# Four groups' attention logits as four products into four quarters of the partitions

## The chip, the cores and the metric

One core of a Trainium2 chip runs the whole program. Its engines are PE (TensorE, with weight loads shown apart as PEld), DVE (VectorE), ACT (ScalarE), POOL (GpSimd) and SP (SyncE, which issues DMAs here). The metric is the device time of one launch in microseconds; the median of three runs of the kernel before is 2103.58 us (2101.95 to 2106.63).

## The reference

Four graph layers run on 3125 nodes with 128 features and 103125 directed edges sorted by destination. Only the fourth, a graph attention layer with 8 heads of 16 channels, is touched:

```python
m = jax.nn.leaky_relu(x_l[src] + x_r[dst] + e, NEG_SLOPE)
alpha = jnp.einsum('ehc,hc->eh', m, att)
amax = jax.ops.segment_max(alpha, dst, num_segments=n)
expa = jnp.exp(alpha - amax[dst])
denom = jax.ops.segment_sum(expa, dst, num_segments=n)
a = expa / (denom[dst] + 1e-16)
out = jax.ops.segment_sum(x_l[src] * a[:, :, None], dst, num_segments=n)
```

Every edge gets one logit per head; the softmax runs over the edges of one destination, which lie side by side.

## The kernel before

The edges are cut into 214 groups of 512. Groups form batches (`batches`): 24 of eight groups, one of six, and four of four at the end. `schedule` lays the work out in 222 slots t, the same on every engine. Each engine's program is written out by hand in that order and meets the others at semaphores; two groups alternate in the banks z_banks, and two batches in the banks 2 and 3 (logits) and 4 and 5 (turned weights).

POOL gathers the source rows of a group with four indirect DMAs (L2203) into a ring; for group g it waits until group g - 6 has been joined. SP loads edge features (L2165), index rows (L2170), and one slot before a batch is over, two tiles `new` that mark where destinations change (L2179), each broadcast over the heads.

PE does in slot t: `join(t)`, four transposes of 128 columns (L2230) that add the gathered rows to the group's bank; `head_sums` (L2241), the logits of group t - 2, of the batch's last group in slot `over` together with the one before; `begin(t + 1)`, six bf16 products (L2221) with the one-hot tile `hot`, and the product with the edge features (L2224); then, if a batch ended 1, 2 or 5 slots ago, `turn_ends` (L2249), `turn_carries` (L2257) or `turn_weights` (L2268, L2271); last `sum_rows` (L2291), eight records for the group that is due, some 14 slots behind, and for two groups in the slots from 198 on. `over` is the first group behind a batch.

A group has 8 lines (heads) of logits. `head_sums` multiplies the 128 bent rows with a window of `att_heads`, a matrix that is zero but for eight columns, so that the product adds to lines 8c to 8c + 7 of the batch's bank and adds zero to the batch's other lines. A full batch fills 64 partitions, and its bank's upper 64 hold what `turn_ends` and `turn_carries` write.

ACT does `keep_ends` (slot over + 1: the ends of the lines, L2324), `fill` (near one-hots, L2345 and L2348), `slope` (L2330: z times 0.2 into one of three buffers `bent`, once head_sums of the group three before has run) and `exponentials` (L2334). DVE does `weigh` (L2461), `add` (L2481), `bend` (L2388: the larger of z and bent), `one_hots` (L2384), and in the slots over, over + 2, over + 3 and over + 4 `scan_alone` (L2395, two running maxima along the lines), `scan_ends` (L2408, L2417, L2418), `scan_all` and `below_top`. After the last slot a feed-forward part runs for 60 us.

Of the kernel before, what the change touches and what calls it, by code (L numbers as in the profile page):

```python
# [10 lines left out]
ALU = mybir.AluOpType  # L11
# [1942 lines left out]
RING = 24  # L1954

# [41 lines left out]
class Batch:  # L1997


    def __init__(self, i, first, n):  # L2000
        self.i, self.first, self.n = i, first, n
        self.over, self.two, self.lines = first + n, i % 2, n * HEADS
# [29 lines left out]
def attention(k, x, h, xr, w_e, acc, rows, own, loops, tables, row_parts):  # L2032
# [39 lines left out]
    def new_rows(b):  # L2072
        return 16 * 2 * sum(a.two == b.two and a.i <= b.i for a in plan)
    with ExitStack() as scope:
# [6 lines left out]
        bent = sb("bent", [P, 3, 4 * P])  # L2081
# [25 lines left out]
        split = k.flag("x_r_split")  # L2107
        z_banks, sum_banks = (k.bank[0], k.bank[1]), (k.bank[6], k.bank[7])
        assert 8 * LINES == 512 and 2 * LINES == P
# [15 lines left out]
        def alphas_of(b):  # L2125
            return bank_of(b)[0:b.lines, :]

        def by_head(j, b):

            return k.e_new[j][b.first:b.over, :].rearrange("c (o e) -> c o e", o=1).to_broadcast([b.n, HEADS, 4 * P])  # L2130
# [7 lines left out]
        def turned_of(u):  # L2138

            b = batch_of(u)  # L2140
            return weight_bank(b).rearrange("p (q v c h) -> p q v c h", q=2, v=4, h=HEADS)[:, :, :, u - b.first, :]

        def ends_of(b, j):
            return bank_of(b)[LINES:LINES + 1, j * P:j * P + b.lines]

        def carries_of(b):
            return bank_of(b)[LINES:LINES + b.lines, 2 * P:2 * P + 2]

        with k.nc.Block() as block:
            @block.sync  # L2150
            def _(e):
                e.wait_ge(loaded.sem, loaded.at(here))
                pair = Registers(k, ENGINE.SP, regs[0:1, 0, :], 2 * groups, s.pairs)
# [54 lines left out]
            def _(e):  # L2208
# [25 lines left out]
                def head_sums(g):  # L2234
                    b = batch_of(g)
                    c = g - b.first
                    low = LINES - HEADS - c * HEADS
                    e.wait_ge(leaky.sem, leaky.at(g + 1))
                    if c == 0 and b.i >= 2:
                        e.wait_ge(less.sem, less.at(3 * (b.i - 2) + 1))  # L2240
                    e.matmul(alphas_of(b), k.att_heads[:, low:low + b.lines], bent[:, g % 3, :],  # L2241
                             start=c == 0, stop=c == b.n - 1).then_inc(*alphas.up())

                def turn_ends(b):
                    if b.i:
                        e.wait_ge(lines_kept.sem, lines_kept.at(4 * b.i))
                    for j, at in enumerate((4 * P - 1, 0)):
                        e.wait_ge(trials.sem, trials.at(2 * b.i + j + 1))
                        e.matmul(ends_of(b, j), trial[0:b.lines, b.two, j, at:at + 1], k.ident[0:b.lines, 0:b.lines],  # L2249
                                 start=True, stop=True).then_inc(*lines_here.up())  # L2250

                def turn_carries(b):
                    if b.i:
                        e.wait_ge(tops.sem, tops.at(3 * b.i))
                    e.wait_ge(chained.sem, chained.at(4 * b.i + 3))
                    for j in range(2):
                        e.matmul(carries_of(b)[:, j:j + 1], taken[:, j, 0:b.lines], k.ident[0:1, 0:1],  # L2257
                                 start=True, stop=True).then_inc(*carries_here.up())

                def turn_weights(b):  # L2260
                    if b.i >= 2:
                        e.wait_ge(weighted.sem, weighted.at(plan[b.i - 2].over))
                        e.wait_ge(filled.sem, filled.at(plan[b.i - 2].over))
# [3 lines left out]
                    for j in range(4):  # L2267
                        e.transpose(bank[:, j * LINES:j * LINES + b.lines], trial[0:b.lines, b.two, 1, j * P:(j + 1) * P],  # L2268
                                    k.ident[0:b.lines, 0:b.lines]).then_inc(*back.up())
                    for j in range(4, 8):  # L2270
                        e.transpose(bank[:, j * LINES:j * LINES + b.lines], last[0:b.lines, b.two, (j - 4) * P:(j - 3) * P],  # L2271
                                    k.ident[0:b.lines, 0:b.lines]).then_inc(*back.up())
# [24 lines left out]
                for t in range(len(due)):  # L2297
                    if t < groups:
                        join(t)
                    for g in summed_in(t):  # L2300
                        head_sums(g)
# [10 lines left out]
            def _(e):  # L2312
                def keep_ends(b):

                    if b.i:
                        e.wait_ge(chained.sem, chained.at(4 * b.i))
                    for j in range(2):
# [6 lines left out]
                        e.activation(to, ends_of(b, j).rearrange("p (c h) -> p h c", h=HEADS), ACT.Copy).then_inc(*lines_kept.up())  # L2324

                def slope(g):
                    e.wait_ge(joined.sem, joined.at(g + 1))
                    if g >= 3:
                        e.wait_ge(alphas.sem, alphas.at(g - 2))
                    e.activation(bent[:, g % 3, :], z_banks[g % 2], ACT.Copy, scale=NEG_SLOPE).then_inc(*sloped.up())  # L2330

                def exponentials(b):
                    e.wait_ge(less.sem, less.at(3 * b.i + 1))
                    e.activation(trial[0:b.lines, b.two, 1, :], trial[0:b.lines, b.two, 1, :], ACT.Exp).then_inc(*exps.up())  # L2334
# [31 lines left out]
            def _(e):  # L2366
                e.memset(acc[:, :, :], 0.0).then_inc(*v.up())
# [18 lines left out]
                def bend(g):  # L2386
                    e.wait_ge(sloped.sem, sloped.at(g + 1))
                    e.tensor_tensor(bent[:, g % 3, :], z_banks[g % 2], bent[:, g % 3, :], ALU.max).then_inc(*leaky.up())  # L2388

                def scan(b, j, initial):  # L2390

                    to, at, what = trial[0:b.lines, b.two, j, :], new[0:b.lines, b.two, j, :], alphas_of(b)
# [4 lines left out]
                def scan_alone(b):  # L2397
                    e.wait_ge(alphas.sem, alphas.at(b.over))
# [6 lines left out]
                def scan_ends(b):  # L2405

                    e.wait_ge(lines_kept.sem, lines_kept.at(4 * b.i + 4))
# [4 lines left out]
                    e.wait_ge(chained.sem, chained.at(4 * b.i + 1))  # L2412
                    for j in range(2):
# [3 lines left out]
                        e.tensor_copy(taken[:, j, 0:b.lines].rearrange("p (c h) -> p h c", h=HEADS), what).then_inc(*chained.up())  # L2417
                    e.tensor_copy(line[:, 0, :, 0], chain[:, 0, :, b.n]).then_inc(*chained.up())  # L2418

                def scan_all(b):  # L2420
                    e.wait_ge(carries_here.sem, carries_here.at(2 * b.i + 2))
                    e.tensor_copy(carry[0:b.lines, :], carries_of(b)).then_inc(*v.up())
# [3 lines left out]
                    for j in range(2):  # L2426
                        scan(b, j, carry[0:b.lines, j:j + 1]).then_inc(*tops.up())

                def below_top(b):
                    top = trial[0:b.lines, b.two, 0, :]  # L2430
                    e.wait_ge(tops.sem, tops.at(3 * b.i + 2))
                    e.tensor_tensor(top, top, trial[0:b.lines, b.two, 1, :], ALU.max).then_inc(*tops.up())
                    e.wait_ge(tops.sem, tops.at(3 * b.i + 3))
                    e.tensor_tensor(trial[0:b.lines, b.two, 1, :], alphas_of(b), top, ALU.subtract).then_inc(*less.up())
                    e.tensor_tensor(fall[:, b.two, 0:1], carry[0:HEADS, 0:1], trial[0:HEADS, b.two, 0, 0:1], ALU.subtract).then_inc(*v.up())
                    t = v.n
                    e.scalar_tensor_tensor(last[0:b.lines, b.two, :], new[0:b.lines, b.two, 1, :], 0.0, top,
# [423 lines left out]
```

## Time and profile before

| | before |
|---|---|
| median of three runs | 2103.58 us |
| the profiled execution | 2101.65 us |
| its span, first to last instruction | 2099.9 us |
| PE busy | 1844.3 us (88%) |
| DVE busy | 1374.1 us (65%) |
| ACT busy | 1035.4 us (49%) |
| POOL busy | 845.8 us (40%) |
| mean granted clock of TensorE | 0.883 |

The attention stage takes the stretch from 848 to 2040 us of the span. "Busy" is the time in which an instruction of that engine runs; matmuls are pipelined, so the distance from one start to the next says more than a record's length. Every fp32 product is two records, one for each pass.

### The profile page before, as it was taken

The page shows a single profiled execution, that of the slowest core. Times are in us where ns is not written, and L with a number is a line of the kernel's source. Part 1 is how long each engine was busy: PE and PEld are TensorE (multiplying, and loading weights), DVE is VectorE, ACT ScalarE, POOL GpSimd, SP SyncE. Part 2 cuts the span into 40 slices and gives each one's busy share as a digit, 9 for nine tenths or more (in the row PEclk, how much of TensorE's full clock was granted, in tenths as well). Part 3 has the DMA queues.
Part 4 walks back from the last instruction along what each step waited for, and adds up shares of the span by engine and source line. Part 5 has one row for each costly group of instructions (what it writes and reads, how often), then busy time and mean ns, then how long its engine had stood idle before and what let it go on. Part 6 is the DMA issues. An engine that isn't in the chain of part 4 may idle for free. (4 is left out here: it accounts for less than half of the span.)

```text
span 2099.9 us, 35427 instructions
## 1 busy us (share of the span) xinstructions
PE 1844.3 (88%) x10749; PEld 1210.3 (58%) x10749; DVE 1374.1 (65%) x3215; ACT 1035.4 (49%) x2285; POOL 845.8 (40%) x884
## 2 busy tenths in 40 slices
PE   5677789997999998789899999999998999898856
PEld 2567765556888875335555555555555555555545
DVE  6999967774533335676666666666666666667775
ACT  0688877753642345124544455444545454543325
POOL 2000000001000000677777777777777777776200
PEclk9555569998999999779999999999999999998877
DMA  3100000001520001333333333333333333332111
GB/s 97 43 2 2 2 9 1 0 20 41 150 79 1 6 2 38 93 89 92 96 93 94 95 94 95 93 94 96 92 92 92 93 91 92 93 92 82 35 36 31
DMA packets 132535, 133.24 MB, mean 63 GB/s; under 512 B 29097, under 2 KB 102402, under 8 KB 132354
## 3 DMA queue, kind: packets, MB, share of 16 engines
q1 hardware_dynamic: 104578, 73.76, 12.1%
q0 software_dynamic: 27776, 57.20, 11.0%
q8 instruction: 96, 1.57, 0.3%
q14 instruction: 85, 0.70, 0.1%
HBM read 126.05 MB, written 4.82 MB: 62 GB/s over the span
## 5 line engine op out<-in xcount | busy, mean ns | idle before, releaser
L2203 POOL DMA_INDIRECT rows<-x_l,src x856 | 822.4, 961 | 307.1 <-issue 250.2
L2330 ACT ACTIVATE bent<-psum 128x512 f32<-128x512 f32 x214 | 126.8, 592 | 379.2 <-PE psum L2230 378.5
L2291 PEld LDWEIGHTS psum<-both,node_hot 128*128 128x128 f32 x1712 | 247.5, 209 | 83.2 <-issue 72.6
L2291 PE MATMUL psum<-both,node_hot 128*128 128x144 f32 x1712 | 293.5, 322 | 0.0
L2388 DVE TENSOR_TENSOR bent<-psum,bent 128x512 f32<-128x512 f32 x214 | 147.5, 689 | 193.0 <-ACT bent L2330 192.8
L2345 ACT ACTIVATE apart<-iota,rel 128x128 bf16<-128x128 f32 x796 | 252.9, 388 | 8.9 <-PE psum L2291 8.9
L2221 PEld LDWEIGHTS psum<-hot,x_r_parts 128*128 x1284 | 115.0, 99 | 232.6 <-issue 217.1
L2224 PE MATMUL psum<-edges,w_e 32*128 32x512 f32 x428 | 247.4, 658 | 0.0
L2241 PE MATMUL psum<-bent,att_heads 128*64 128x512 f32 (+2 forms) x428 | 242.3, 661 | 0.0
L2221 PE MATMUL psum<-hot,x_r_parts 128*128 128x256 bf16 x1284 | 186.6, 282 | 49.4 <-DVE hot L2384 48.6
L2481 DVE TENSOR_TENSOR acc<-acc,psum 128x144 f32 x428 | 128.7, 301 | 134.1 <-PE psum L2291 96.4
L1299 PE MATMUL psum<-halves,counts 128*128 128x257 f16 (+1 forms) x1725 | 197.0, 276 | 8.4 <-DVE tmp L1499 4.2
L823 ACT ACTIVATE counts<-psum x179 | 179.8, 1004 | 46.5 <-PE psum L797 22.3
L1184 POOL TENSOR_TENSOR ht<-ht,mix_rows 128x512 f32<-128x512 f32 (+1 forms) x7 | 7.8, 1149 | 458.6 <-ACT mix_rows L1225 458.6
L1299 PEld LDWEIGHTS psum<-halves,counts 128*128 128x128 f16 (+1 forms) x1725 | 170.6, 99 | 34.9 <-DVE tmp L1499 4.5
L797 PE MATMUL psum<-keys,x 128*128 128x125 f16 x1431 | 164.5, 300 | 0.0
L2230 PE MATMUL psum<-ident,rows 128*128 128x128 f32 x856 | 145.1, 297 | 10.7 <-DMA rows<-x_l,src 10.6
L2461 DVE TENSOR_TENSOR both<-rows,psum 128x512 f32<-128x512 f32 x214 | 142.8, 667 | 2.3 <-PE psum L2271 2.1
L797 PEld LDWEIGHTS psum<-keys,x 128*128 128x128 f16 x1431 | 135.3, 135 | 0.0
L973 PE MATMUL psum<-att,nodes 128*128 128x391 f32 x400 | 131.9, 491 | 0.0
L2348 ACT ACTIVATE node_hot<-apart 128x512 f32<-128x512 bf16 (+1 forms) x214 | 128.4, 600 | 6.8
L2230 PEld LDWEIGHTS psum<-ident,rows 128*128 128x128 f32 x856 | 114.6, 155 | 26.4 <-DMA rows<-x_l,src 22.0
(343 smaller groups left out, 2393.9 us busy)
## 6 DMA issues: line engine op xcount, KB each, us to landing
rel_row<-e_rel_rows SPq DMA_DIRECT2D x107, 256.0 KB
edges<-edge_t SPq DMA_DIRECT2D x428, 32.0 KB
rows<-x_l,src POOLq DMA_INDIRECT x856
edge_part<-edge_t SPq DMA_DIRECT2D x40, 320.0 KB, 3.1
ht<-x SPq DMA_DIRECT2D x6, 256.0 KB, 2.8
new<-e_new_before SPq DMA_DIRECT2D x24, 64.0 KB
new<-e_new_behind SPq DMA_DIRECT2D x24, 64.0 KB
x_l<-rows SPq DMA_DIRECT2D x4, 320.0 KB
```

The costliest lines, as they stand in the source:

```text
L797: last = e.matmul(to[i - j * STRIDE], lows[hot], keys[hot], start=False, stop=True, skip_group_check=True)
L823: e.activation(to, of, ACT.Copy).then_inc(*copied.up())
L1299: last = e.matmul(ps, counts[:, i, b * P:b * P + rows], halves[:, i, :], start=i == 0, stop=i == s.nb - 1)
L2203: e.indirect_dma_start(rows[:, g % ring, j * ROW:(j + 1) * ROW], None, k.xl, bass.IndirectOffsetOnAxis(ap=src[:, at:at + 1], axis=0)).then ...
L2221: e.matmul(z[:, half], row_parts.parts[:, bass.ds(blocks[j], 1), q, :].rearrange("p o f -> p (o f)"), hot[:, two, half], start=j + q == 0, ...
L2224: e.matmul(z, w_e[:, :], edges[:, g % edge_slots, :], start=False, stop=False).then_inc(*products.up())
L2230: final = e.matmul(z[:, j * P:(j + 1) * P], rows_at(g)[:, j * P:(j + 1) * P], k.ident[:, :], start=False, stop=j == 3, is_transpose=True)
L2241: e.matmul(alphas_of(b), k.att_heads[:, low:low + b.lines], bent[:, g % 3, :], start=c == 0, stop=c == b.n - 1).then_inc(*alphas.up())
L2291: final = e.matmul(to, near_hot[:, at, j, :], both[:, at, j, :], start=j % 2 == 0, stop=j % 2 == 1)
L2345: e.activation(apart[:, u % 2, j, :], iota[:, :], ACT.Abs, bias=rel[:, 4 * u + j:4 * u + j + 1], scale=-1.0).then_inc(*far.up())
L2388: e.tensor_tensor(bent[:, g % 3, :], z_banks[g % 2], bent[:, g % 3, :], ALU.max).then_inc(*leaky.up())
L2461: e.tensor_tensor(both[:, at, :, 0:D].rearrange("p v (h c) -> p v h c", c=CH), rows_at(u).rearrange("p (v h c) -> p v h c", v=4, h=HEADS), ...
```

## The change

The logits of up to four groups of a batch (a quad) are made in one visit. Each group's product has 32 columns of `att_heads` and writes its own quarter of the partitions, 32c' to 32c' + 31 for the group's place c' in the quad; the batch's second quad adds to lines 8 to 15 of each quarter. So a batch's lines are spread over all 128 partitions, half of which stay zero or unused. Quads of a full batch are made in slots first + 5 and over. From that follow the rest: six buffers `bent` (BENT = 6) instead of three; tiles `trial`, `last`, `carry` and `taken` used over 128 partitions; `new` loaded with four DMAs per side (one per quarter) where there was one, and blanked once by DVE; the lines' ends and carries moved to the bank of the turned weights, where `turn_ends` now waits for that bank's last readers; `turn_weights` as eight products with a 128 x 64 choice of the identity, instead of eight transposes; `keep_ends` and `scan_ends` with access patterns that follow the new order.

```diff
-        bent = sb("bent", [P, 3, 4 * P])
+        bent = sb("bent", [P, BENT, 4 * P])
...
+    quads = [(b, lo, hi) for b in plan for lo, hi in b.quads]
...
         def summed_in(t):
-            ends = [b.over - 1 for b in plan]
-            return [g for g in (t - 2, t - 1) if 0 <= g < groups and (g == t - 1) == (g in ends)]
+            return [(b, lo, hi) for b, lo, hi in quads if t == b.first + hi + (hi < b.n)]
...
+        used = k.ident[:, :].rearrange("p (j q h) -> p j q h", j=4, h=HEADS)[:, :, 0:2, :]
...
         def ends_of(b, j):
-            return bank_of(b)[LINES:LINES + 1, j * P:j * P + b.lines]
+            return weight_bank(b)[0:1, j * P:(j + 1) * P]
         def carries_of(b):
-            return bank_of(b)[LINES:LINES + b.lines, 2 * P:2 * P + 2]
+            return weight_bank(b)[:, 2 * P:2 * P + 2]
...
                         if b.i >= 2:
                             e.wait_ge(less.sem, less.at(3 * (b.i - 1)))
+                        else:
+                            e.wait_ge(blank.sem, blank.at(1))
                         for j in range(2):
-                            e.dma_start(new[0:b.lines, b.two, j, :], by_head(j, b)).then_inc(*new_here[b.two].up(16))
+                            for column in range(4):
+                                of = by_head(j, b, column)
+                                e.dma_start(new[32 * column:32 * column + HEADS * of.shape[0], b.two, j, :],
+                                            of).then_inc(*new_here[b.two].up(16))
...
-                def head_sums(g):
-                    b = batch_of(g)
-                    c = g - b.first
-                    low = LINES - HEADS - c * HEADS
-                    e.wait_ge(leaky.sem, leaky.at(g + 1))
-                    if c == 0 and b.i >= 2:
+                def head_sums(b, lo, hi):
+                    low = LINES - HEADS - 2 * lo
+                    e.wait_ge(leaky.sem, leaky.at(b.first + hi))
+                    if lo == 0 and b.i >= 2:
                         e.wait_ge(less.sem, less.at(3 * (b.i - 2) + 1))
-                    e.matmul(alphas_of(b), k.att_heads[:, low:low + b.lines], bent[:, g % 3, :],
-                             start=c == 0, stop=c == b.n - 1).then_inc(*alphas.up())
+                    for c in range(lo, hi):
+                        column = 32 * (c - lo)
+                        final = e.matmul(alphas_of(b)[column:column + 32, :], k.att_heads[:, low:low + 32],
+                                         bent[:, (b.first + c) % BENT, :], start=lo == 0, stop=c + 4 >= b.n)
+                    final.then_inc(*alphas.up())
...
                 def turn_ends(b):
-                    if b.i:
-                        e.wait_ge(lines_kept.sem, lines_kept.at(4 * b.i))
+                    if b.i >= 2:
+                        e.wait_ge(weighted.sem, weighted.at(plan[b.i - 2].over))
+                        e.wait_ge(filled.sem, filled.at(plan[b.i - 2].over))
                     for j, at in enumerate((4 * P - 1, 0)):
                         e.wait_ge(trials.sem, trials.at(2 * b.i + j + 1))
-                        e.matmul(ends_of(b, j), trial[0:b.lines, b.two, j, at:at + 1], k.ident[0:b.lines, 0:b.lines],
+                        e.matmul(ends_of(b, j), trial[:, b.two, j, at:at + 1], k.ident[:, :],
                                  start=True, stop=True).then_inc(*lines_here.up())
...
+                    for j in range(8):
+                        of = trial[:, b.two, 1, j * P:(j + 1) * P] if j < 4 else last[:, b.two, (j - 4) * P:(j - 3) * P]
+                        e.matmul(bank[:, j * LINES:(j + 1) * LINES], of, used, start=True, stop=True).then_inc(*back.up())
...
                 def slope(g):
                     e.wait_ge(joined.sem, joined.at(g + 1))
-                    if g >= 3:
-                        e.wait_ge(alphas.sem, alphas.at(g - 2))
+                    if g >= BENT:
+                        e.wait_ge(alphas.sem, alphas.at(quads_by(g - BENT)))
...
+                e.memset(new[:, :, :, :], 0.0).then_inc(*blank.up())
+                e.memset(taken[:, :, :], 0.0).then_inc(*v.up())
                 e.memset(acc[:, :, :], 0.0).then_inc(*v.up())
```

## Rows read from the trace of the kernel before

**Rows 1.** The page's forty slices: busy tenths of PE and POOL, TensorE's granted clock.
```profile
PE   5677789997999998789899999999998999898856
...
POOL 2000000001000000677777777777777777776200
PEclk9555569998999999779999999999999999998877
```
**Rows 2.** POOL's gathers: group of 853 to 1837 us; all, by duration.
```profile
L2203 POOL DMA_INDIRECT rows<-x_l,src x771 | 739.7, 959 | 246.0 <-issue 226.7 <-PE psum L2230 17.7 <-DVE both L2461 1.5
...
L2203 POOL DMA_INDIRECT rows<-x_l,src x856: 938/944/1666, 851.2 to 1961.8; - x172
```
**Rows 3.** PE's timeline (start, us, work): the joins of groups 24, 192 and 213.
```profile
988.15 0.60 PE L2230 MATMUL psum<-ident,rows 128*128 128x128 f32 x4
...
1862.56 0.60 PE L2230 MATMUL psum<-ident,rows 128*128 128x128 f32 x4
...
2000.02 0.93 PE L2230 MATMUL psum<-ident,rows 128*128 128x128 f32 x4
```
**Rows 4.** POOL's timeline: the last gathers of groups 24 and 192.
```profile
982.50 0.95 POOL L2203 DMA_INDIRECT rows<-x_l,src  x1 [0.30 <-issue]
...
1836.90 0.94 POOL L2203 DMA_INDIRECT rows<-x_l,src  x1 [0.30 <-issue]
```
**Rows 5.** PE's timeline, a batch's stall and a plain slot.
```profile
1332.50 0.93 PE L2221 MATMUL psum<-hot,x_r_parts 128*128 128x256 bf16 x6 [1.66 <-DVE hot L2384]
...
1335.45 0.55 PE L2257 MATMUL psum<-ident,taken 1*64 1x1 f32 x4 [0.97 <-DVE line L2418]
1335.93 2.29 PE L2291 MATMUL psum<-both,node_hot 128*128 128x144 f32 x8
1338.02 1.06 PE L2230 MATMUL psum<-ident,rows 128*128 128x128 f32 x4
...
1344.28 0.60 PE L2230 MATMUL psum<-ident,rows 128*128 128x128 f32 x4
1344.81 1.07 PE L2241 MATMUL psum<-bent,att_heads 128*64 128x512 f32 x2
1345.81 0.83 PE L2221 MATMUL psum<-hot,x_r_parts 128*128 128x256 bf16 x6
...
1348.71 0.60 PE L2230 MATMUL psum<-ident,rows 128*128 128x128 f32 x4
```
**Rows 6.** PE's timeline: a double visit, and a join with no visit behind it.
```profile
1320.85 1.93 PE L2241 MATMUL psum<-bent,att_heads 128*64 128x512 f32 x4
1322.71 0.83 PE L2221 MATMUL psum<-hot,x_r_parts 128*128 128x256 bf16 x6
...
1325.60 0.60 PE L2230 MATMUL psum<-ident,rows 128*128 128x128 f32 x4
1326.04 0.82 PE L2221 MATMUL psum<-hot,x_r_parts 128*128 128x256 bf16 x6
```
**Rows 7.** Busy time by window: window, us, PE, PEld, DVE, ACT, POOL, clock, DMA.
```profile
900.00:920.00 20.00, 16.16 (x54) 6.61 (x53) 16.80 (x26) 2.40 (x7) 15.73 (x15) 0.71 0.25 73
940.00:960.00 20.00, 16.77 (x83) 8.62 (x81) 13.76 (x30) 10.05 (x28) 15.43 (x16) 0.99 0.34 91
```
**Rows 8.** PE's timeline: turn_weights of one batch, and what follows.
```profile
1352.05 0.46 PE L2268 MATMUL psum<-ident,trial 64*128 64x64 f32 x4
...
1352.69 1.25 PE L2291 MATMUL psum<-both,node_hot 128*128 128x144 f32 x8
```
**Rows 9.** DVE's timeline: the first memset, scans over 64 and over 48 lines.
```profile
848.75 3.06 DVE L2367 MEMSET acc<- 128x3600 f32 x1 [2.10 <-PEq L1847]
...
1322.82 2.32 DVE L2395 TENSOR_TENSOR_SCAN trial<-new,psum 64x512 f32<-64x512 bf16 x2 [0.28 <-PE psum L2241]
...
1897.59 2.31 DVE L2395 TENSOR_TENSOR_SCAN trial<-new,psum 48x512 f32<-48x512 bf16 x2
```
**Rows 10.** SP's timeline: the issue of one load of new rows.
```profile
1044.91 0.66 SPq L2179 DMA_DIRECT2D new<-e_new_before  x1
```

More of the change, by code:

```diff
@@ L1954 @@
 RING = 24
+BENT = 6
 class RowParts:
@@ L2001, in __init__ @@
         self.i, self.first, self.n = i, first, n
-        self.over, self.two, self.lines = first + n, i % 2, n * HEADS
+        self.over, self.two = first + n, i % 2
+        self.quads = [(lo, min(lo + 4, n)) for lo in range(0, n, 4)]
+        self.runs = [(0, n)] if n % 4 == 0 else self.quads
 def batches(groups):
@@ L2072, in new_rows, with quads_by, moves_by @@
     def new_rows(b):
-        return 16 * 2 * sum(a.two == b.two and a.i <= b.i for a in plan)
+        return 16 * 2 * 4 * sum(a.two == b.two and a.i <= b.i for a in plan)
+    quads = [(b, lo, hi) for b in plan for lo, hi in b.quads]
+    def quads_by(g):
+        return sum(b.first + lo <= g for b, lo, _ in quads)
+    def moves_by(i):
+        return sum(2 + 2 * len(b.runs) for b in plan[:i])
     with ExitStack() as scope:
@@ L2125, in alphas_of, with by_head, by_group, in_quads @@
         def alphas_of(b):
-            return bank_of(b)[0:b.lines, :]
-        def by_head(j, b):
-            return k.e_new[j][b.first:b.over, :].rearrange("c (o e) -> c o e", o=1).to_broadcast([b.n, HEADS, 4 * P])
+            return bank_of(b)
+        def by_head(j, b, column):
+            of = k.e_new[j][b.first + column:b.over:4, :]
+            return of.rearrange("c (o e) -> c o e", o=1).to_broadcast([of.shape[0], HEADS, 4 * P])
+        def by_group(row, lo, hi):
+            return row.rearrange("p (j q h) -> p h q j", j=4, h=HEADS)[:, :, lo // 4:-(-hi // 4), 0:min(4, hi - lo)]
+        def in_quads(x):
+            return x.rearrange("p h (q j) -> p h q j", j=min(4, x.shape[2]))
+        used = k.ident[:, :].rearrange("p (j q h) -> p j q h", j=4, h=HEADS)[:, :, 0:2, :]
         def rows_at(g):
@@ L2263, in turn_weights, with turn_carries @@
                         e.wait_ge(filled.sem, filled.at(plan[b.i - 2].over))
+                    for j, at in enumerate((4 * P - 1, 0)):
+                        e.wait_ge(trials.sem, trials.at(2 * b.i + j + 1))
+                        e.matmul(ends_of(b, j), trial[:, b.two, j, at:at + 1], k.ident[:, :],
+                                 start=True, stop=True).then_inc(*lines_here.up())
+                def turn_carries(b):
+                    e.wait_ge(chained.sem, chained.at(moves_by(b.i + 1) - 1))
+                    for j in range(2):
+                        e.matmul(carries_of(b)[:, j:j + 1], taken[:, j, :], k.ident[0:1, 0:1],
+                                 start=True, stop=True).then_inc(*carries_here.up())
+                def turn_weights(b):
                     e.wait_ge(exps.sem, exps.at(2 * b.i + 1))
@@ L2299, in _ @@
                         join(t)
-                    for g in summed_in(t):
-                        head_sums(g)
+                    for b, lo, hi in summed_in(t):
+                        head_sums(b, lo, hi)
                     if t + 1 < groups:
@@ L2315, in keep_ends @@
                     if b.i:
-                        e.wait_ge(chained.sem, chained.at(4 * b.i))
+                        e.wait_ge(chained.sem, chained.at(moves_by(b.i)))
                     for j in range(2):
@@ L2387, in bend @@
                     e.wait_ge(sloped.sem, sloped.at(g + 1))
-                    e.tensor_tensor(bent[:, g % 3, :], z_banks[g % 2], bent[:, g % 3, :], ALU.max).then_inc(*leaky.up())
+                    at = bent[:, g % BENT, :]
+                    e.tensor_tensor(at, z_banks[g % 2], at, ALU.max).then_inc(*leaky.up())
                 def scan(b, j, initial):
-                    to, at, what = trial[0:b.lines, b.two, j, :], new[0:b.lines, b.two, j, :], alphas_of(b)
+                    to, at, what = trial[:, b.two, j, :], new[:, b.two, j, :], alphas_of(b)
                     if j:
@@ L2411, in scan_ends @@
                         NONE, ALU.add, ALU.max).then_inc(*chained.up())
-                    e.wait_ge(chained.sem, chained.at(4 * b.i + 1))
+                    e.wait_ge(chained.sem, chained.at(moves_by(b.i) + 1))
                     for j in range(2):
@@ L2416, in scan_ends @@
                             what = what[:, :, ::-1]
-                        e.tensor_copy(taken[:, j, 0:b.lines].rearrange("p (c h) -> p h c", h=HEADS), what).then_inc(*chained.up())
+                        for lo, hi in b.runs:
+                            e.tensor_copy(by_group(taken[:, j, :], lo, hi), in_quads(what[:, :, lo:hi])).then_inc(*chained.up())
                     e.tensor_copy(line[:, 0, :, 0], chain[:, 0, :, b.n]).then_inc(*chained.up())
@@ L2426, in scan_all @@
                     for j in range(2):
-                        scan(b, j, carry[0:b.lines, j:j + 1]).then_inc(*tops.up())
+                        scan(b, j, carry[:, j:j + 1]).then_inc(*tops.up())
                 def below_top(b):
-                    top = trial[0:b.lines, b.two, 0, :]
+                    top = trial[:, b.two, 0, :]
                     e.wait_ge(tops.sem, tops.at(3 * b.i + 2))
-                    e.tensor_tensor(top, top, trial[0:b.lines, b.two, 1, :], ALU.max).then_inc(*tops.up())
+                    e.tensor_tensor(top, top, trial[:, b.two, 1, :], ALU.max).then_inc(*tops.up())
                     e.wait_ge(tops.sem, tops.at(3 * b.i + 3))
-                    e.tensor_tensor(trial[0:b.lines, b.two, 1, :], alphas_of(b), top, ALU.subtract).then_inc(*less.up())
+                    e.tensor_tensor(trial[:, b.two, 1, :], alphas_of(b), top, ALU.subtract).then_inc(*less.up())
                     e.tensor_tensor(fall[:, b.two, 0:1], carry[0:HEADS, 0:1], trial[0:HEADS, b.two, 0, 0:1], ALU.subtract).then_inc(*v.up())
                     t = v.n
-                    e.scalar_tensor_tensor(last[0:b.lines, b.two, :], new[0:b.lines, b.two, 1, :], 0.0, top,
+                    e.scalar_tensor_tensor(last[:, b.two, :], new[:, b.two, 1, :], 0.0, top,
                                                    ALU.is_lt, ALU.mult).then_inc(*less.up())
```

38 lines of the change are left out of this document (12 added, 26 removed).

## Prediction

> **What bounds the kernel now.** I read the page from the top: its busy shares and its forty slices, then the costliest groups, then who waited for whom on POOL, then the timelines of PE and POOL side by side. The change touches only the attention stage, 848 to 2040 us of the span. In its slices (17 to 37) PE is at 9 tenths, mostly, and POOL at 7 [rows 1]. Seven tenths is POOL's ceiling: a gather takes 944 ns (median) and 0.30 us pass before the next; over 771 of them they make 739.7 + 771 x 0.30 = 971 us, 1.26 us each, 40.3 us for a batch of eight groups (32 gathers). It stood still for others 17.7 + 1.5 us, of which 27 x 0.30 us is the usual gap, so 11 us [rows 2]. So POOL could hardly go faster, and PE is only a little slower. The lag shows it: there are four gathers and one run of four L2230 products (join) per group, so both can be counted. Group 24's join starts at 988.15, its last gather at 982.50: 5.7 us. Group 192: 1862.56 against 1836.90, 25.7 us [rows 3, 4]. PE takes (1862.56 - 988.15) / 21 = 41.64 us a batch, POOL 40.3; the lag grows until the ring of six (POOL waits for joined of g - 6) stops POOL. PE is the bound, with 1.3 us a batch between it and the next one.
>
> **What a batch is made of on PE.** A plain slot runs from join to join in 4.43 us (1344.28 to 1348.71), all of it work, 1.00 of it the head products (1344.81 to 1345.81) [rows 5]. A double visit takes 1.86 (1320.85 to 1322.71) [rows 6], so one product costs 0.86 us, two passes of 0.43 (each is two records), and a visit costs 0.14 beside its passes; the join before it takes 0.53, but 0.44 where no head product follows (1325.60 to 1326.04) [rows 5, 6]: 0.23 a visit in all. Eight slots of 4.43 are 35.5; the rest up to 41.6 is small products per batch and one stall: in slots over + 1 and over + 2 PE waits 1.66 us for the hot tile and 0.97 for the chained line, and then runs at half clock (the run of eight sums lasts 2.29, elsewhere 1.25) [rows 5, 8].
>
> **Head products.** Before, a full batch has six single visits and one double: 6 x (0.09 + 1.00) + 0.09 + 1.86 = 8.49 us. One single visit (slot over + 2) stands right ahead of the 1.66 us wait; taking it out lengthens the wait. So 7.40 us are on the path. After, there are two visits of four products. No row shows two products side by side in different quarters of the array's columns, so the price is bounded: one after another, 8 x 0.43 + 0.23 = 3.67 a visit; side by side wholly, 0.86 + 0.23 = 1.09. I take a value between: each product is two passes through the same quarter, which can't overlap each other, and all rows of a run start in program order. So the first pass of B can run beside the second of A and so on: five pass times instead of eight, 5 x 0.43 + 0.23 = 2.38. Two visits: 4.76. The passes stay 0.43 each, since as many columns are moved.
>
> The Trainium skill ("TensorE: Matmul & The Clock Gate", Part 3: Packing small matmuls) says that products in different column tiles run concurrently, about 4 ns apart, 2.38 times faster for three of 32 columns, and that matmuls keep program order in start and end. The first rule alone would give the 1.09, the second with two passes the 2.38; no run here shows either yet.
>
> **Added on PE.** turn_weights: eight transposes, 0.64 us (1352.05 to 1352.69) [rows 8], become ordinary products of two passes, so 16 records. The nearest row has the same 64 moving columns and 128 weight columns, 0.08 each: 1.28. The dearer bound is the join's record with 128 moving columns, 0.44 / 4 = 0.11: 1.74. I take the first, since those are its shapes: +0.64. turn_ends moves 128 columns instead of 64: four records of 0.11 instead of 0.08, +0.12. Sum on the path of a full batch: -7.40 + 4.76 + 0.76 = -1.88 us, so 39.8 us.
>
> **Edits that I cost at nothing.** The scans, the exponential and the subtractions work on 128 partitions instead of 64 with the same 512 columns; a pair of 48-line scans takes 2.31 us, one of 64 lines 2.32 [rows 9]. If that were wrong, DVE has a third of its time free. Six bent buffers are needed for quads and no slope waits on them: quad 0 to 3 is done in slot over' + 5 before slope(first + 6). SP issues eight small loads per batch instead of two (0.66 us for one [rows 10]); at as much each that is 6 x 0.66 = 4.0 us more, less if the price goes with the bytes, which stay the same. They stand ahead of one fetch, which waits some 5 us for products anyway, and its edges are needed two slots later. Uncovered it would cost 4.0 us a batch, but then PE must wait for edges, for which no wait stands now. turn_ends now waits for the weights of batch i - 2, last used in slot over - 3 (full batches): no wait. Behind it on PE stand the sums and the next join. The two memsets on DVE (the accumulator's 3600 columns took 3.06 us [rows 9], so 2048 and 256 columns at most 2.0) put off the first hot tile by up to 2 us; POOL has then started and sets the pace, so nothing.
>
> **What is late next.** At 39.8 us PE is below POOL's 40.3, so up to group 192 gathers set the time: its last one comes 11 us earlier, 1825.9, and join follows at most the 5.7 us of group 24 behind, say 4. 1830 instead of 1862.6: -32.5 us. After that slots have two sums each and batches of four; the joins of groups 192 to 213 stand (2000.02 - 1862.56) / 21 = 6.5 us apart [rows 3], against 5.0 for four gathers, so PE and the chain through ACT and DVE bind again. Per batch PE loses one hidden visit, one of 1.09 and one of 1.95, and gets one of 2.38: -0.66, four times -2.6; turn_weights now lies in the stall three times, and is exposed twice at the end, where PE has long waits and may run at half clock: 2 x 0.64 up to 2 x 1.28, taken as +1.5. Tail -1. The whole: -33.5. The profiled execution had 2101.65 us (span 2099.9), so 2068; the median of the runs is 1.9 higher, 2103.6, and the forecast on it is 2070.
>
> **Rivals.**
> B, wholly side by side: visit 1.09, batch 41.64 - 7.40 + 2.18 + 0.76 = 37.2. POOL still sets 40.3, so the bulk gives the same 32.5; the tail 4 x (3.04 - 1.09) - 1.5 = 6.3. Time 2065. Against it speak the two passes of a product, of which the second now starts 0.43 us behind the first. For it speaks the rule of the Trainium skill's page named above.
> C, no overlap at all, slower: 7.34 + 0.76 against 7.40, +0.70 a batch. PE is the bound from group 24 on, so 21 x 0.70 = 14.7; tail 4 x 0.63 + 1.5 = 4; memset 1. Time 2123, and with the 0.11 records 10 us more. It decides from where four products take more than about 3.3 us. For it: no product in this trace runs beside another; consecutive passes are 0.43 apart.
> D, the clock: with the head product gone the stall in over + 2 grows from 1.66 to 2.6 us, and PE works less. At 900 to 920, where it had few sums, 16.2 of 20 us busy, the granted clock was 0.71; at 940 to 960, with sums and a small lag, 0.99 [rows 7]. A second such half-speed stretch a batch costs 1.04 in the sums (2.29 against 1.25) and 0.46 in the join (1.06 against 0.60), 1.5 us [rows 5, 8], and a little more if the next products fall into it, which is what A saves. Then hardly a change, 2100; one in two batches gives 2086. Against it: PE that falls behind isn't idle, so it gets its clock back.
>
> **Numbers.** A 0.48 at 2070, B 0.15 at 2065, C 0.22 at 2123, D 0.15 from 2086 to 2102. The likeliest is A. The range runs from 2058 to 2104: A, B and D hold 0.78; C is left out. Faster by over 0.2% (4 us, about what a measurement of this kernel tells from no change): A, B and a third of D, 0.68. Same: the rest of D, 0.10. Slower: C, 0.22.
>
> **What would show it.** Start to start of the run of eight L2241 records to the next L2221: 2.2 (A), 0.95 (B), 3.5 (C). The lag of group 192's join: 3 to 7 us in A and B, 26 in C. POOL's waits for joined before 1830 gone. POOL's last gather of group 192 near 1826. The clock digits of the attention slices, 9 now [rows 1]: 7 or 8 there speaks for D. The prediction is wrong if gathers themselves change their 1.26 us, or if a wait for new rows or edges shows up on DVE or PE.

## The result, and the profile after

| | before | after |
|---|---|---|
| median | 2102.07 us (10 runs) | 2087.49 us (9 runs, 2084.36 to 2091.75) |
| span of the profiled execution | 2099.9 us | 2088.4 us |
| TensorE's mean granted clock | 0.883 | 0.832 |

The ratio is 0.993, 95% interval 0.992 to 0.9941: faster by 14.6 us, where 33.5 were forecast. First the page's slices after, PE, POOL and the clock [rows 1].

```profile
PE   5677789997999998778899999989999999997756
...
POOL 2000000001000000577777777777777777777100
PEclk9555569998999999669978978888888888987767
```

POOL reads as before. Most of the clock's nines in the attention slices are now eights, the sign that the prediction had named for D, and at the end there are sixes and sevens. Next, PE's timeline: the joins (L2259 now) of groups 24, 192 and 213, and POOL's last gather of group 192 [rows 3, 4].

```profile
986.12 0.66 PE L2259 MATMUL psum<-ident,rows 128*128 128x128 f32 x4 [0.20 <-DMA rows<-x_l,src]
...
1835.14 0.60 PE L2259 MATMUL psum<-ident,rows 128*128 128x128 f32 x4
...
1982.83 0.60 PE L2259 MATMUL psum<-ident,rows 128*128 128x128 f32 x4
```
```profile
1828.87 0.94 POOL L2232 DMA_INDIRECT rows<-x_l,src  x1 [0.30 <-issue]
```

Three stretches come out of these, each as after against before. Up to group 192: 1835.14 against 1862.56, -27.4 us, at (1835.14 - 986.12) / 21 = 40.43 us a batch, the gathers' pace, with a lag of 6.3 us where it was 25.7. From 192 to 213: 147.7 against 137.5, +10.2. Behind 213: 105.6 against 99.9, +5.7. Together -11.5, the difference of the spans (the profiled execution took 2090.25 us, 2.8 more than the median of the nine runs, so the medians differ by more). So the bulk gave about what was forecast and the end took more than half of it back.

PE's timeline of one batch [rows 5, 6, 8]:

```profile
1320.97 0.60 PE L2259 MATMUL psum<-ident,rows 128*128 128x128 f32 x4
1323.95 1.46 PE L2250 MATMUL psum<-hot,x_r_parts 128*128 128x256 bf16 x6 [2.38 <-DVE hot L2411]
...
1327.99 2.29 PE L2314 MATMUL psum<-both,node_hot 128*128 128x144 f32 x8
...
1334.35 2.29 PE L2314 MATMUL psum<-both,node_hot 128*128 128x144 f32 x8
...
1339.26 1.25 PE L2314 MATMUL psum<-both,node_hot 128*128 128x144 f32 x8
1340.34 0.60 PE L2259 MATMUL psum<-ident,rows 128*128 128x128 f32 x4
1340.87 1.06 PE L2270 MATMUL psum<-bent,att_heads 128*32 128x512 f32 x8
1341.87 0.83 PE L2250 MATMUL psum<-hot,x_r_parts 128*128 128x256 bf16 x6
...
1343.68 1.10 PE L2295 MATMUL psum<-ident,trial 128*128 128x64 f32 x8
...
1345.51 1.20 PE L2314 MATMUL psum<-both,node_hot 128*128 128x144 f32 x8
```

The four products, eight records, take 1.00 us from start to next start (1340.87 to 1341.87), as long as one product took. turn_weights takes 1.83. The wait for hot is 2.38 us instead of 1.66, and behind it two runs of sums are at half clock (2.29) where before it was one. Busy time by window shows how long the half clock was granted, after and then before (columns as in [rows 7]):

```profile
1324.00:1337.60 13.60, 13.60 (x46) 9.50 (x47) 8.77 (x23) 5.33 (x14) 10.39 (x11) 0.50 0.34 92
```
```profile
1335.10:1341.90 6.80, 6.45 (x23) 4.26 (x24) 3.68 (x11) 2.59 (x7) 5.27 (x6) 0.50 0.44 127
```

So 13.6 us at half clock instead of 6.8 in this batch. Over the bulk, from group 24 to 192, the granted clock is 0.86 instead of 0.95; from that some 11 and 4 us a batch at half clock are an estimate. The idle time itself hardly changed, since the 0.97 us for the chained line is mostly gone: between 1000 and 1800 PE waited 48.3 us for hot and the chained line, before 52.4.

### The profile page after: what moved, and what is told of

Read it like the earlier page. It is cut to its first block and busy times, and to the rows that moved or that the text cites. A ratio compares the mean times of both kernels' runs of the same rounds, so it can differ in the third digit from the quotient of the medians.

```text
span 2088.4 us, 36012 instructions
## 1 busy us (share of the span) xinstructions
PE 1810.9 (87%) x10981; PEld 1287.0 (62%) x10981; DVE 1369.8 (66%) x3219; ACT 1031.6 (49%) x2287; POOL 845.7 (40%) x884
## 5 line engine op out<-in xcount | busy, mean ns | idle before, releaser
L2314 PEld LDWEIGHTS psum<-both,node_hot 128*128 128x128 f32 x1712 | 269.3, 225 | 98.9 <-issue 87.1
L2314 PE MATMUL psum<-both,node_hot 128*128 128x144 f32 x1712 | 316.0, 339 | 2.1 <-DVE acc L2510 2.1
L2253 PE MATMUL psum<-edges,w_e 32*128 32x512 f32 x428 | 284.8, 749 | 7.2 <-DMA edges<-edge_t 7.2
L2250 PE MATMUL psum<-hot,x_r_parts 128*128 128x256 bf16 x1284 | 211.1, 309 | 67.1 <-DVE hot L2411 66.0
L2250 PEld LDWEIGHTS psum<-hot,x_r_parts 128*128 x1284 | 135.8, 109 | 147.0 <-issue 122.4
L2259 PE MATMUL psum<-ident,rows 128*128 128x128 f32 x856 | 154.9, 312 | 15.6 <-DMA rows<-x_l,src 15.3
L2259 PEld LDWEIGHTS psum<-ident,rows 128*128 128x128 f32 x856 | 122.4, 164 | 36.4 <-DMA rows<-x_l,src 27.6
```

Of the source, the lines that this page charges most:

```text
L2250: e.matmul(z[:, half], row_parts.parts[:, bass.ds(blocks[j], 1), q, :].rearrange("p o f -> p (o f)"), hot[:, two, half], start=j + q == 0, ...
L2253: e.matmul(z, w_e[:, :], edges[:, g % edge_slots, :], start=False, stop=False).then_inc(*products.up())
L2259: final = e.matmul(z[:, j * P:(j + 1) * P], rows_at(g)[:, j * P:(j + 1) * P], k.ident[:, :], start=False, stop=j == 3, is_transpose=True)
L2314: final = e.matmul(to, near_hot[:, at, j, :], both[:, at, j, :], start=j % 2 == 0, stop=j % 2 == 1)
```

## The experiments

The columns are joins read from each run's PE timeline: us a batch from group 24 to 192, the stretch 192 to 213, and what is left of the span. Ratios are to the kernel before on the same chip.

| run | median | ratio, 95% | batch | 192-213 | behind |
|---|---|---|---|---|---|
| before (profiled) | 2102.07 | | 41.64 | 137.5 | 99.9 |
| after | 2087.49 | 0.993 [0.992, 0.9941] | 40.43 | 147.7 | 105.6 |
| e1 edges first | 2086.91 | 0.9913 [0.9898, 0.9928] | 40.49 | 143.0 | 104.8 |
| e5 filler | 2087.96 | 0.9924 [0.9909, 0.994] | 40.44 | 141.3 | 105.5 |
| e7 both | 2076.28 | 0.9861 [0.9844, 0.9879] | 40.18 | 138.8 | 105.1 |
| e8 before, eight loads | 2111.98 | 1.0038 [1.0024, 1.0051] | 41.50 | 144.6 | 99.1 |
| e2 before, quads only | 2172.86 | 1.0312 [1.0295, 1.0329] | 44.37 | 145.0 | 100.2 |
| e3 after, three gathers | 2078.06 | 0.9881 [0.9856, 0.9905] | 39.83 | 146.3 | 104.2 |
| e4 before, three gathers | 2101.94 | 0.9982 [0.9973, 0.9992] | 41.45 | 139.1 | 100.9 |
| e6 weights twice | 2129.96 | 1.0113 [1.0065, 1.0161] | 41.60 | 145.9 | 112.4 |
| e9 after, slope first | 2082.11 | 0.9885 [0.9869, 0.9902] | 40.07 | 142.5 | 105.6 |
| e10 slope, edges first | 2078.51 | 0.9872 [0.9855, 0.9888] | 40.22 | 139.4 | 104.5 |
| e11 = e9, three gathers | 2024.40 | 0.9613 [0.9596, 0.9629] | 37.53 | 140.9 | 104.9 |
| e12 before, slope first | 2077.74 | 0.9873 [0.9856, 0.9889] | 40.76 | 131.8 | 99.0 |
| e15 = e12, three gathers | 2075.43 | 0.985 [0.9822, 0.9879] | 40.61 | 131.8 | 98.9 |
| e13 = e10 and fillers | 2075.88 | 0.9844 [0.9816, 0.9872] | 40.22 | 135.2 | 107.1 |

The first gather starts between 851.2 and 856.4 in these runs, before anything that was edited; so the stretches are compared, and spans or medians only beyond some 5 us. Each stretch is read from one execution. The four runs with three gathers leave out part of the computation and serve only to show PE's own pace.

**The quarters alone, e2.** The order of quads without the quarters:

```diff
-            return [g for g in (t - 2, t - 1) if 0 <= g < groups and (g == t - 1) == (g in ends)]
+            return [b.first + c for b in plan for lo in range(0, b.n, 4) for c in range(lo, min(lo + 4, b.n))
+                    if t == b.first + min(lo + 4, b.n) + (min(lo + 4, b.n) < b.n)]
```
(and `bent[:, g % 6, :]`, slope waiting for `alphas.at(g - 5)`)

> The kernel before, with six bent buffers and the head products of four groups in one visit, but each product 64 columns wide into the same lines as before: the changed kernel's order without its four quarters. Theory (the gain in the bulk comes from products that run side by side in four quarters): a run of eight records takes 8 x 0.43 = 3.4 us and more, a batch keeps its 41 to 42 us, and the time stays within 4 us of the kernel before. Rival (fewer visits and six buffers are what helps): the eight records take 3.4 us too, but the batch comes down to POOL's 40.3 and 15 us or more are gained.

PE's timeline of e2:

```profile
1322.39 1.09 PE L2221 MATMUL psum<-hot,x_r_parts 128*128 128x256 bf16 x6 [2.51 <-DVE hot L2384]
...
1326.09 2.29 PE L2291 MATMUL psum<-both,node_hot 128*128 128x144 f32 x8
...
1332.44 2.29 PE L2291 MATMUL psum<-both,node_hot 128*128 128x144 f32 x8
...
1338.85 3.65 PE L2241 MATMUL psum<-bent,att_heads 128*64 128x512 f32 x8
1342.43 0.83 PE L2221 MATMUL psum<-hot,x_r_parts 128*128 128x256 bf16 x6
```

Eight records into the same lines take 3.58 us, into four quarters 1.00. But the time was 68 us above the kernel before, a miss of both theories: head work fell from 8.49 to two visits of some 3.67, and yet a batch rose by 2.7 us. The wait for hot is 0.85 us longer (2.51 against 1.66), and the half-speed stretch holds a second run of sums (+1.04) with the join and the hot and edge products around it. This is read from the timeline: with the head product out of slot over + 2 the wait is longer and half clock lasts longer, and the changed kernel shows the same.

**PE's own pace, e3 and e4.** Both kernels with three gathers a group from group 24 on:

```diff
-                    for j in range(4):
+                    for j in range(4 if g < ring else 3):
```

> The changed kernel, with three gathers per group instead of four from group 24 on (the fourth quarter of the rows is stale, so part of the computation is left out). POOL then needs 30 us a batch. Theory (gathers set the time of the changed kernel up to group 192, at 40.3 us a batch, and PE alone would take some 37): a batch takes 36 to 38.5 us, the time falls by 35 to 80 us. Rival (the chain through ACT and DVE, or a PE at half clock, is as slow as the gathers): 40 us a batch, under 10 us less.

> The kernel before, with the same three gathers from group 24 on (part of the computation left out in the same way). Theory (PE is its bound): a batch keeps 41 to 41.6 us and the time falls by at most 10 us. Rival (gathers or their memory traffic were a bound too): over 15 us less.

The kernel before keeps 41.45: PE was its bound. The changed kernel comes to 39.83, hardly under the gathers' 40.3, and its median fell by 9.4 us: that is the rival's forecast, not the 36 to 38.5 of the theory. Products alone would give B's 37.2 plus the 0.6 by which turn_weights and turn_ends were dearer, 37.8; the other 2.0 us are lost elsewhere.

**turn_weights twice, e6.**

```diff
+                    for j in range(8):
+                        of = ...
+                        e.matmul(bank[:, j * LINES:(j + 1) * LINES], of, used, start=True, stop=True)
```

> The changed kernel, with the eight products of turn_weights issued twice in each batch. One issue takes 1.8 us at full and 3.6 at half clock. Theory (bulk hidden behind gathers, tail exposed): the same bulk up to group 192 within 2 us; in the tail three visits hidden or half hidden and two exposed, 5 to 10 us more in all. Rival (turn_weights delays the path in the bulk too): 24 x 1.8 = 43 us more.

The bulk is not covered, a miss, though the rival's 43 us were not reached either: 1.8 us more took a batch from 40.43 to 41.60, as 39.83 + 1.8 = 41.6 says, 25 us over the bulk. The tail is 5.0 us longer, as forecast: from group 192 to 213 1.8 us less, behind 213 6.8 more.

**The end: e1, e5, e7, e8.** e1 moves one line on SP; e8 gives the kernel before eight loads:

```diff
+                    fetch(g)
                     b = batch_at(g, -1)
...
-                    fetch(g)
```
```diff
-                            e.dma_start(new[0:b.lines, b.two, j, :], by_head(j, b)).then_inc(*new_here[b.two].up(16))
+                            for c in range(4):
+                                lo, hi = b.n * c // 4, b.n * (c + 1) // 4
+                                e.dma_start(new[lo * HEADS:hi * HEADS, b.two, j, :], by_head(j, b, lo, hi)).then_inc(*new_here[b.two].up(16))
```

> The changed kernel, with one thing moved on SP: the edges of the group that closes a batch are fetched before SP waits for the marks of batch i - 2 and issues the eight loads of new rows, not behind them. Theory S (the eight loads, 5.2 us of issue, stand ahead of the edges in the short batches at the end, where PE waits 7.2 us for edges): those waits go, and with them part of the half-speed stretches behind them, so 5 to 10 us less than the changed kernel, about 2079. Rival K (the tail is slow through TensorE's clock and the dearer turn_weights alone; the wait for edges only stands where PE would have waited for the chained line anyway): 0 to 2 us less. Up to group 192 nothing changes in either.

> The kernel before, with each batch's new rows loaded by eight DMAs of a quarter of the lines instead of two; nothing else. Theory S: 5 us of issue ahead of the edges in four short batches cost 3 to 10 us in the tail, with waits for edges on PE, and nothing in the bulk. Rival K: no difference (within 2 us).

SP's timeline of the changed kernel, one short batch, and who PE waited for behind 1835 (waits: us, times, longest):

```profile
1904.44 2.63 SPq L2207 DMA_DIRECT2D new<-e_new_before  x4
1907.12 2.54 SPq L2207 DMA_DIRECT2D new<-e_new_behind  x4
1909.85 1.83 SPq L2189 DMA_DIRECT2D edges<-edge_t  x4
```
```profile
PE psum L2250 <- DVE hot L2411: 8.5, 5, 2.4
PE psum L2253 <- DMA edges<-edge_t: 7.2, 3, 2.7
PE psum L2286 <- DVE taken L2446: 5.7, 2, 3.5
PE psum L2286 <- DVE line L2447: 4.8, 2, 2.7
```

and the same waits in e8:

```profile
PE psum L2226 <- DMA edges<-edge_t: 6.3, 3, 2.6
```

The eight loads cost 0.65 us each though they move a quarter of the bytes [rows 10], and stand ahead of the edges. e8 has the loss in the kernel before: 192 to 213 takes 144.6 instead of 137.5, the bulk nothing. In the whole time e8 is 8.1 us slower by the medians, its interval clear of 1. In e1 the wait for edges is gone and the stretch takes 4.7 us less; the median's gain of 0.6 us is within what the starts differ, the ratio's is 0.17%, and the intervals overlap. S is a part of the loss.

But e1 takes away only a part of S. Behind 1835 the carries' wait has grown to

```profile
PE psum L2286 <- DVE taken L2446: 15.8, 5, 4.8
```

from 5.7 and 4.8 above, and DVE waits for the index rows (`rel_row`), which SP loads behind the next group's edges and so still behind the eight loads. After, then e1:

```profile
DVE hot L2411 <- DMA rel_row<-e_rel_rows: 6.6, 2, 3.3
```
```profile
DVE hot L2411 <- DMA rel_row<-e_rel_rows: 4.4, 2, 2.3
```

The kernel before has no such wait there, e8 has 5.7 us of it. On DVE `scan_ends` stands behind the hot tile made from them, and PE's carries behind that. In e10 (below), which fetches the edges first too, DVE's and PE's timelines have:

```profile
1941.49 0.35 DVE L2413 TENSOR_SCALAR hot<-rel_row,place 128x512 bf16<-128x512 int16 x1 [3.76 <-DMA rel_row<-e_rel_rows]
...
1942.41 0.16 DVE L2449 COPY line<-chain 1x8 f32<-1x8 f32 x1
```
```profile
1942.55 0.58 PE L2286 MATMUL psum<-ident,taken 1*128 1x1 f32 x2 [4.91 <-DVE taken L2448]
```

So e8 tells better what the eight loads cost, and e1 shows only a part of it. No run loads the index rows ahead of them too.

e5 puts idle products before PE's waits; e7 is e1 and e5:

```diff
+                    for _ in range(n):
+                        e.matmul(k.bank[3 - b.two][:, 0:256], row_parts.parts[:, 0, 0, :],
+                                 row_parts.parts[:, 0, 0:2, :].rearrange("p o f -> p (o f)"), start=True, stop=True)
```

> The changed kernel, with products of no use (14 of 128 x 256 bf16 into the idle logit bank) on PE in each batch's slot over + 2 ahead of the wait for the hot tile, 14 more ahead of the chained line in the last 16 slots, and 26, 8 and 34 in the last batch's waits. Theory K (the granted clock, 0.85 in the bulk and 0.77 in the tail, makes the tail slow): the clock in the tail goes above 0.85, the two last turn_weights cost under 2 us each instead of 3.6, 4 to 8 us less than the changed kernel, about 2082. Up to group 192 the time stays, since gathers set it there. Rival: the fillers only take the place of waits and delay what comes behind them, 0 to 5 us more.

> Both edits together. If S and K are both parts of the loss in the tail, the gains add: 10 to 15 us less than the changed kernel, 2073 to 2077. If they are the same loss seen twice, no better than the better of the two alone.

In e5 the clock from 1838 to 1980 is 0.89 instead of 0.77 and the stretch 192 to 213 takes 6.4 us less, but the median did not move. The two last turn_weights took 1.83 and 1.95 us, as forecast, and yet nothing was won behind 213 (105.5): the fillers there took as long. With both edits the stretch takes 8.9 us less, less than the sum of 4.7 and 6.4, which speaks for partly the same loss. The median, 2076.28, is 11 us under the changed kernel's, more than the two alone, which moved it by 0.6 and -0.5. How far the two losses are one stays open.

**The stall itself: e9 to e15.** ACT's timeline of the changed kernel shows why hot comes late:

```profile
1320.00 0.21 ACT L2348 ACTIVATE line<-psum 1x64 f32<-1x64 f32 x1 [5.92 <-PE psum L2280]
...
1320.37 1.26 ACT L2370 ACTIVATE apart<-iota,rel 128x128 bf16<-128x128 f32 x4
1321.66 0.63 ACT L2373 ACTIVATE node_hot<-apart 128x512 f32<-128x512 bf16 x1
1322.19 0.58 ACT L2355 ACTIVATE bent<-psum 128x512 f32<-128x512 f32 x1
```

The join of slope's group ran from 1317.1, but ACT stands in keep_ends for turn_ends until 1320.00, then fills; slope starts at 1322.19, bend and hot follow, PE goes on at 1323.95.

```diff
                     b = batch_at(t, 1)
+                    if b and t < groups:
+                        slope(t)
                     if b:
                         keep_ends(b)
...
-                    if t < groups:
+                    if t < groups and not b:
                         slope(t)
```

> The changed kernel, with one order changed on ACT: in slot over + 1 the slope of that slot's group comes ahead of keep_ends and of the fill, not behind them. Theory Q (PE's 2.3 us wait for the hot tile in each batch, and the 13 us at half clock behind it, come from ACT standing in keep_ends until turn_ends and then in fill, so that slope, bend and the next hot tile are late; this took back what the head products gave): the wait for hot falls under 0.5 us a batch and the clock in the bulk rises from 0.85 to 0.93 or more. Gathers still set the bulk, so nothing up to group 192 but a smaller lag; in the tail 2 to 3 us a short batch, 6 to 15 us in all. Rival: the late slope is hidden and the next wait (the chained line) takes its place: 0 to 3 us.

> The changed kernel with the slope ahead of keep_ends and with the closing group's edges fetched ahead of the new rows. Theory Q and S together: 10 to 20 us less than the changed kernel, 2068 to 2077. If the wait for edges becomes longer where the wait for hot is gone, more of the gain is in this edit than it had alone.

> The changed kernel with the slope ahead of keep_ends and three gathers per group from group 24 on (part of the computation left out). It shows PE's own pace. Theory Q: a batch takes 36 to 37.5 us, against 39.8 with the old order. Rival (something else holds PE at 39.8): 39 us or more.

> The kernel before, with the slope ahead of keep_ends and nothing else. Theory Q: the stall was 2.6 us a batch and the half-speed stretch 2 us more, so a batch falls from 41.6 to the gathers' 40.3 or a little above, and the kernel gains 20 to 35 us without any of the change. Rival: under 5 us, since the carries' wait takes its place.

The wait for hot is gone in e9 and the clock from 1000 to 1800 is 0.92 instead of 0.86, but a wait for the chained line of some 2 us a batch takes its place. In time e9 and e10 are under the changed kernel by 5.4 and 9.0 us by the medians, by 9.5 and 12.2 by the ratios: the lower end of the forecasts (6 to 15, 10 to 20). PE's own pace goes from 39.83 (e3) to 37.53 (e11), so the order on ACT is worth 2.3 us a batch there. That is not the idle time, which grew. PE's waits from 1000 to 1800 in e3, then in e11:

```profile
PE psum L2250 <- DVE hot L2411: 46.5, 20, 2.4
```
```profile
PE psum L2286 <- DVE line L2449: 66.1, 22, 3.1
```

What shrank is the half clock: the bulk's granted clock is 0.86 in e3 and 0.92 in e11. The same edit alone in the kernel before, e12, gives 27 us, more than the whole change. PE's waits in e12, 1000 to 1800:

```profile
PE psum L2257 <- DVE line L2420: 43.9, 20, 2.4
```

> The kernel before, with the slope ahead of keep_ends and three gathers per group from group 24 on (part of the computation left out). It shows the own pace of the kernel before on PE once the stall on hot is gone, beside 37.5 us a batch for the changed kernel with the same two edits. If four products in four quarters run wholly side by side and a record of turn_weights costs what it did in the changed kernel, the difference is 3 to 4.5 us: 40.5 to 42 us a batch here, and since 40.8 was measured with all gathers, 40.5 to 40.8. If most of the 1.2 us a batch that the change gained came from elsewhere, it is below 39.

40.61 against e11's 37.53: with the wait for hot out of the way in both, the change saves PE 3.1 us a batch; with the old order on ACT it was 41.45 against 39.83, 1.6. So 1.5 us a batch of what the change saves was lost to the old order. A wait for the chained line is left in both (3.0 us a batch in e11, 2.2 in e15). With four gathers, only the step from 40.76 to 40.07 is to be had.

> The changed kernel with the slope ahead of keep_ends, the closing group's edges ahead of the new rows, and fillers on PE: 14 idle products ahead of each chained-line wait, 26, 8 and 34 in the last batch's waits. Theory K (what is left of the loss behind group 192 after the two orders, 139 + 105 us against 132 + 99 for the kernel before with the slope first, is half clock): 3 to 8 us less than with the two orders alone, about 2073. Rival (it is turn_weights' sixteen records and the longer path through them): no less than 2077.

The clock from 1837 to 1976 is 0.89 and 192 to 213 takes 4.2 us less than in e10, but behind 213 it is 107.1 instead of 104.5: fillers there got in the way. 2075.88 against 2078.51, with intervals that overlap: not told apart. No version that computes everything beat e12 by more than the runs differ. Behind group 192 e10 takes 13 us more than e12 (243.9 against 230.8). A part is still SP: behind 1835 DVE waits 7.0 us for index rows in e10 and 1.8 in e12. How the rest divides is not shown.

## Why the prediction went wrong

The forecast was -33.5 us, -32.5 up to group 192 and -1 behind it; the spans gave -11.5, -27.4 and +15.9. The step that failed is the tail: it put SP's loads at nothing, and the dearer turn_weights with its half clock at 1.5 us. The tail is 16.9 of the 22 us that are missing. The head products and the stall were wrong too, but up to group 192 the gathers hid that.

**The bound** was read rightly: e4 frees POOL and a batch stays at 41.45. **What is late next**, POOL at 40.3, was right: 40.43, POOL's waits for joins no longer above the usual 0.30 us, 27.4 us gained where 32.5 were put down (the last gather came 3 us later than forecast, the lag was 6.3 instead of 4).

**Head products: the value taken was wrong.** Case A let the next product start only with the second pass of the one before it, so five pass times for four products. Views of PE and PEld from 1340.8 to 1341.0 show four matmuls already started and all eight weight loads within 0.16 us:

```profile
1340.87 0.64 PE L2270 MATMUL psum<-bent,att_heads 128*32 128x512 f32 x4
```
```profile
1340.87 0.16 PEld L2270 LDWEIGHTS psum<-bent,att_heads 128*32 128x32 f32 x8 [0.17 <-issue]
```

The four records start within 0.02 us and the other four 0.43 us later. That fits the four first passes together and then the four second ones, though a record does not say which pass it is. The price is B's, 1.09 with the visit, not 2.38. The rule of the Trainium skill ("TensorE: Matmul & The Clock Gate", Part 3) on products side by side holds here for fp32 too.

**The stall was sized wrong.** I had seen that taking the head product out of over + 2 lengthens the wait for hot, and counted no gain for it; but I kept the half-speed stretch behind it as long as it was. It grew from one run of sums to two. D was a rival with a chance of its own, while it came together with B and took 1.5 us a batch of what the change saves (1.6 us by e4 and e3, 3.1 by e15 and e11). That PE's pace came out at 39.8, the figure of A, is luck, misses that cancel: products 2.6 us cheaper, turn_weights and turn_ends 0.6 dearer, and 2.0 more, for which the longer half clock is the cause that the traces show.

**Added on PE.** turn_weights took 1.83, the dearer bound (1.74), not 1.28; turn_ends 0.52 (forecast 0.43).

**SP was costed at nothing, wrongly at the end.** The cover named, a wait of some 5 us for products, exists in full batches. In batches of four SP waits for the marks of batch i - 2 instead and comes late, so 5.2 us of issue fall on the edges and on the index rows behind them: 7.1 us by e8, of which e1 wins back 4.7.

**The tail** was put at -1 and was +15.9 (10.2 + 5.7). Beside SP's loads there is half clock (0.77 against 0.85 before, 6.4 us by e5, partly the same loss) and, behind group 213, turn_weights twice on the path at half clock. PE's timeline of the last one, after and then before:

```profile
2013.09 1.60 PE L2295 MATMUL psum<-ident,trial 128*128 128x64 f32 x8 [4.80 <-DVE fall L2469]
2014.49 1.92 PE L2295 MATMUL psum<-ident,last 128*128 128x64 f32 x8
2016.33 0.82 PE L2304 MATMUL psum<-factor,is_first 8*128 8x136 f32 x2
```
```profile
2027.94 0.57 PE L2268 MATMUL psum<-ident,trial 32*128 32x32 f32 x4 [5.09 <-DVE fall L2440]
...
2028.76 0.80 PE L2281 MATMUL psum<-factor,is_first 8*128 8x136 f32 x2
```

3.24 us for 0.82, and the one ahead of it is as much dearer: some 5 of the 5.7 us. This is read from the timelines and fits e6's +6.8; it was not isolated, since the fillers of e5 and e13 cost as much as they freed or more.

The sign was right and the time lies in the range, but the gain was 14.6 us by the medians where 33.5 were forecast.

## What to carry to other kernels

Work that stands ahead of a wait on the same engine is cover; when it is taken out, price the longer wait and the half-clock work behind it, which can be more than the work was (e2). Look first at who makes the wait: one reordered step on ACT was worth more here than a new layout of the logits. And check a cover for small DMAs in the short iterations at the end, where queues stand differently.

## What was not expected of the hardware

Fp32 products of 32 columns in four quarters run at 3.6 times the speed of four that share lines (3.58 against 1.00 us for eight records). In the batches shown, a wait of 2.38 us was followed by 13.6 us at half clock, and one of 1.66 us with 0.97 behind it by 6.8 us. The length of the wait alone does not decide it: in e15 a wait of 2.19 us for the chained line, ending at 1330.30, was followed by no half clock at all (granted 1.00 from 1320 to 1345). An SP load cost 0.65 us of issue with a quarter of the bytes, as a whole one did.
